# Four heads of the final attention on four row groups, with two-bank maxima and exponentials

### What does this kernel compute?

```python
def _L3_ffn_ref(X, g1, g2, Wq, Wkc, Wvc, Wo, ...):
    ...
    nx = _rmsnorm(X, g1)
    Q = (nx @ Wq.T).reshape(B, S, H, dk).transpose(0, 2, 1, 3)
    Kc = nx @ Wkc.T
    Vc = nx @ Wvc.T
    scores = jnp.einsum('bhsd,btd->bhst', Q, Kc) * scale
    attn = jax.nn.softmax(scores, axis=-1)
    out = jnp.einsum('bhst,btd->bhsd', attn, Vc)
    out = out.transpose(0, 2, 1, 3).reshape(B, S, d) @ Wo.T
    X = X + out
    nx = _rmsnorm(X, g2)
    ...
```

### What does the change do?

`attention` becomes `shared_attention`. The four heads of the queries stay on the 32 partitions where the projection leaves them, and the key projection's weights are tiled four times so that the keys appear on all four groups of 32 rows. Score matmuls contract over 32 rows of their head's group. Two heads fill two neighbouring banks, and one maximum or one exponential covers both. Three pairs of banks rotate among all these uses. The maxima are split into a bfloat16 high and low part, transposed for all heads of a batch together, and added to the scores by a two-row bfloat16 matmul per head and tile. The value matmuls write 32 columns per head, the totals come from matmuls of their own with ones as weights, into another bank. The logarithm, the reciprocal's exponential and the division are done once per batch for all heads. The score tiles `a` of the second batch are interleaved with `b` and `v` of the first. The weights come with the stage's pack, the zero-filled buffers are gone.

```diff
-def attention(k, label, n_iter, HP, dh, src, kv, n_kv, w_dram, shared_kv=False, bias=None, w_fixed=None):
...
+def shared_attention(k, label, src, w):
...
+        q, key = sb("q", [P, B, T]), sb("k", [P, B, T])
+        v = sb("v", [P, B, TT, DK4])
+        ncol, nb, row = sb("ncol", [P, B, TT, H4]), sb("nb", [P, B, TT, H4, DK4], BF16), sb("row", [P, B, T], BF16)
+        identb, onesb = sb("identb", [P, P], BF16), sb("onesb", [P, P], BF16)
+        ex = sb("ex", [P, TT, PAIRS4, 2, T])
+        inv, o = sb("inv", [P, B, T]), sb("o", [P, B, T])
+        SUMS, TOTALS = 6, 7
+        order = [("a", 0, t) for t in range(TT)] + [("th", 0, 0)]
+        for t in range(TT):
+            order += [("b", 0, t), ("a", 1, t)] + ([("v", 0, t - 1)] if t else [])
+        order += [("v", 0, TT - 1), ("th", 1, 0), ("b", 1, 0), ("w", 0, 0)]
+        for t in range(1, TT):
+            order += [("b", 1, t), ("v", 1, t - 1)]
+        order += [("v", 1, TT - 1), ("w", 1, 0)]
...
+        uses = [("p", 0, 0, 0), ("p", 1, 0, 0), ("p", 2, 0, 0)]
+        for what, c, t in order:
+            if what in "ab":
+                uses += [(what, c, t, p) for p in range(PAIRS4)]
+            elif what in ("th", "w"):
+                uses.append((what, c, t, 0))
+        turn = {use: i for i, use in enumerate(uses)}
+        def bank(what, c, t=0, p=0):
+            return 2 * (turn[what, c, t, p] % 3)
+        def readers(what, c, t=0, p=0):
+            past, pc, pt, pp = uses[turn[what, c, t, p] - 3]
+            if past == "p":
+                return (("qc0", "kc0"), ("qc1", "kc1"), ("vc0", "vc1"))[pc]
+            return ({"a": f"m{pc}.{pt}.{pp}", "b": f"e{pc}.{pt}.{pp}", "th": f"rc{pc}", "w": f"res{pc}"}[past],)
...
+            nc.gpsimd.memset(nb[:], 0.0).then_inc(filled, 1)
+            nc.gpsimd.memset(onesb[:], 1.0).then_inc(filled, 1)
+            nc.gpsimd.tensor_copy(identb[:], k.ident[:]).then_inc(filled, 1)
...
+                M(ps[:, 2 * c], w["wq"], src[:, c], start=True, stop=True).then_inc(*st.sem(f"q{c}"))
+                M(ps[:, 2 * c + 1], w["wk"], src[:, c], start=True, stop=True).then_inc(*st.sem(f"k{c}"))
+                for t in range(TT):
+                    mm = M(ps[:, 4 + c, t * DK4:(t + 1) * DK4], src[:, c, t * P:(t + 1) * P], w["wv"], start=True, stop=True)
+                mm.then_inc(*st.sem(f"v{c}"))
+            pe.wait_ge(filled, 3)
+            for what, c, t in order:
+                if what in ("a", "b"):
+                    if what == "a" and t == 0:
+                        pe.wait_ge(*st.at(f"qc{c}"))
+                        pe.wait_ge(*st.at(f"kc{c}"))
+                    elif what == "b" and t == 0:
+                        pe.wait_ge(*st.at(f"rc{c}"))
+                    tile = slice(t * P, (t + 1) * P)
+                    for p in range(PAIRS4):
+                        for reader in readers(what, c, t, p):
+                            pe.wait_ge(*st.at(reader))
+                        for i in range(2):
+                            d, at = head(2 * p + i), bank(what, c, t, p) + i
+                            if what == "a":
+                                mm = M(ps[:, at], q[d, c, tile], key[d, c], start=True, stop=True)
+                            else:
+                                M(ps[:, at], key[d, c, tile], q[d, c], start=True, stop=False)
+                        if what == "a":
+                            mm.then_inc(*st.sem(f"a{c}.{t}.{p}"))
+                    if what == "b":
+                        for p in range(PAIRS4):
+                            for i in range(2):
+                                d, at = slice(DK4 * (2 * p + i), DK4 * (2 * p + i) + 2), bank(what, c, t, p) + i
+                                mm = M(ps[:, at], onesb[d], row[d, c], start=False, stop=True, tile_position=(DK4 * (2 * p + i), 0))
+                            mm.then_inc(*st.sem(f"b{c}.{t}.{p}"))
+                elif what == "th":
+                    pe.wait_ge(*st.at(f"lo{c}"))
+                    for reader in readers(what, c):
+                        pe.wait_ge(*st.at(reader))
+                    for j in range(TT):
+                        mm = M(ps[:, bank(what, c), j * P:(j + 1) * P], nb[:, c, j].rearrange("p h n -> p (h n)"), identb[:],
+                               start=True, stop=True)
+                    mm.then_inc(*st.sem(f"th{c}.0"))
+                elif what == "v":
+                    if t == 0:
+                        pe.wait_ge(*st.at(f"vc{c}"))
+                        if c:
+                            pe.wait_ge(*st.at(f"o{c - 1}"))
+                    for at, weights in ((SUMS, v[:, c, t]), (TOTALS, k.ones[:, 0:DK4])):
+                        for p in range(PAIRS4):
+                            pe.wait_ge(*st.at(f"e{c}.{t}.{p}"))
+                            for i in range(2):
+                                mm = M(ps[head(2 * p + i), at], weights, ex[:, t, p, i], start=(t == 0), stop=(t == TT - 1),
+                                       skip_group_check=True)
+                    mm.then_inc(*st.sem(f"v{c}.{t}"))
+                else:
+                    pe.wait_ge(*st.at(f"o{c}"))
+                    for reader in readers(what, c):
+                        pe.wait_ge(*st.at(reader))
+                    M(ps[:, bank(what, c)], w["wo"], o[:, c], start=True, stop=True).then_inc(*st.sem(f"w{c}.0"))
...
+            A = nc.scalar.activation
+            for c in range(B):
+                act.wait_ge(*st.at(f"q{c}"))
+                A(q[:, c], ps[:, 2 * c], ACT.Copy).then_inc(*st.sem(f"qc{c}"))
+            for c in range(B):
+                for t, p in two:
+                    act.wait_ge(*st.at(f"b{c}.{t}.{p}"))
+                    if c:
+                        act.wait_ge(*st.at(f"v{c - 1}.{t}"))
+                    at = bank("b", c, t, p)
+                    A(ex[:, t, p], ps[:, at:at + 2], ACT.Exp, scale=SCALE).then_inc(*st.sem(f"e{c}.{t}.{p}"))
+                act.wait_ge(*st.at(f"v{c}.{TT - 1}"))
+                A(inv[:, c], ps[:, TOTALS], ACT.Ln).then_inc(*st.sem(f"ln{c}"))
+                act.wait_ge(*st.at(f"ln{c}"))
+                A(inv[:, c], inv[:, c], ACT.Exp, scale=-1.0).then_inc(*st.sem(f"inv{c}"))
...
+            def maxima(c):
+                for t, p in two:
+                    dve.wait_ge(*st.at(f"a{c}.{t}.{p}"))
+                    at = bank("a", c, t, p)
+                    V.tensor_reduce(ncol[:, c, t, 2 * p:2 * p + 2], ps[:, at:at + 2], AX, ALU.max, negate=True)\
+                        .then_inc(*st.sem(f"m{c}.{t}.{p}"))
+                if c == 0:
+                    dve.wait_ge(filled, 1)
+                dve.wait_ge(*st.at(f"m{c}.{TT - 1}.{PAIRS4 - 1}"))
+                V.tensor_copy(nb[:, c, :, :, 0], ncol[:, c]).then_inc(*st.sem(f"hi{c}"))
+                dve.wait_ge(*st.at(f"hi{c}"))
+                V.tensor_tensor(nb[:, c, :, :, 1], ncol[:, c], nb[:, c, :, :, 0], ALU.subtract).then_inc(*st.sem(f"lo{c}"))
+                dve.wait_ge(*st.at(f"th{c}.0"))
+                V.tensor_copy(row[:, c], ps[:, bank("th", c)]).then_inc(*st.sem(f"rc{c}"))
+            for c in range(B):
+                dve.wait_ge(*st.at(f"k{c}"))
+                V.tensor_copy(key[:, c], ps[:, 2 * c + 1]).then_inc(*st.sem(f"kc{c}"))
+                dve.wait_ge(*st.at(f"v{c}"))
+                V.tensor_copy(v[:, c].rearrange("p t n -> p (t n)"), ps[:, 4 + c, 0:P]).then_inc(*st.sem(f"vc{c}"))
+            for c in range(B):
+                maxima(c)
+            for c in range(B):
+                dve.wait_ge(*st.at(f"inv{c}"))
+                V.tensor_tensor(o[:, c], inv[:, c], ps[:, SUMS], ALU.mult).then_inc(*st.sem(f"o{c}"))
+                dve.wait_ge(*st.at(f"w{c}.0"))
+                V.tensor_tensor(k.y[:, c], k.y[:, c], ps[:, bank("w", c)], ALU.add).then_inc(*st.sem(f"res{c}"))
...
-        attention(k, "t7s", 1, H4, DK4, hn, hn, T, k.dram["attn4"], shared_kv=True)
+        shared_attention(k, "t7s", hn, w)
...
+                   ("wq", i["L3_ffn_Wq"].T), ("wk", np.tile(i["L3_ffn_Wkc"].T, (1, H4))), ("wv", i["L3_ffn_Wvc"].T), ("wo", i["L3_ffn_Wo"].T)]
...
-    arrays["attn4"] = np.concatenate([i["L3_ffn_" + n].T for n in ("Wq", "Wkc", "Wvc", "Wo")], axis=1)[None]
```

More of the change, by code:

```diff
@@ L889, in _ @@
                     pool.wait_ge(*st.at("saved", c, T - 1))
-def attention(k, label, n_iter, HP, dh, src, kv, n_kv, w_dram, shared_kv=False, bias=None, w_fixed=None):
+def shared_attention(k, label, src, w):
     nc, ps = k.nc, k.ps
[L901 to L909, removed]
+    SCALE = 1.0 / math.sqrt(DK4)
+    PAIRS4 = H4 // 2
     with ExitStack() as ctx:
@@ L912, in sb @@
             return ctx.enter_context(nc.sbuf_tensor(f"{label}_{name}", shape, dt))
[L914 to L967, removed]
-        block = ctx.enter_context(nc.Block())
[L970 to L989, removed]
+        q, key = sb("q", [P, B, T]), sb("k", [P, B, T])
@@ new lines, in shared_attention @@
```

(102 more changed lines are left out.)

### Where does the old version spend its time?

One profiled execution on the slowest core, in us unless ns is written; L12 is line 12 of the kernel. 1 busy time (PEld: TensorE's weight loads), 2 busy tenths in 40 slices (PEclk: granted clock), 3 DMA queues, 4 the chain that ended last, 5 costly groups with the idle time before them and its releaser, 6 DMA issues. The chain is left out here.

```text
span 4724.1 us, 82263 instructions
## 1 busy us (share of the span) xinstructions
PE 4135.0 (88%) x25322; PEld 2378.3 (50%) x25322; DVE 2861.7 (61%) x13564; ACT 2329.2 (49%) x6588; POOL 913.8 (19%) x4350
## 2 busy tenths in 40 slices
PE   6789999999999999999898999678888888888788
PEld 2247777777777777777732334222333323333223
DVE  4546666666666666666654444546666667666323
ACT  3335655555565556565533334224555544455433
POOL 0123333333333333333231000200011000000002
PEclk8889999999999999999999999768888888888889
DMA  0000000000000000000001000011112111211000
GB/s 9 24 7 2 2 2 2 2 2 2 2 2 2 2 2 2 2 2 2 20 16 46 0 1 1 29 59 43 53 46 64 54 60 52 64 45 44 14 17 5
DMA packets 48983, 94.51 MB, mean 20 GB/s; under 512 B 11440, under 2 KB 31936, under 8 KB 48288
## 3 DMA queue, kind: packets, MB, share of 16 engines
q1 hardware_dynamic: 48544, 89.24, 5.9%
HBM read 72.89 MB, written 15.39 MB: 19 GB/s over the span
## 5 line engine op out<-in xcount | busy, mean ns | idle before, releaser
L761 PE MATMUL ps<-g_h,w_p 128*128 128x128 f32 x4096 | 918.6, 306 | 0.0
L2138 ACT ACTIVATE t_ex<-ps 128x1024 f32<-128x1024 f32 (+1 forms) x480 | 471.9, 1021 | 570.8 <-PE ps L2085 557.1
L761 PEld LDWEIGHTS ps<-g_h,w_p 128*128 128x128 f32 x4096 | 618.0, 191 | 0.0
L757 PE MATMUL ps<-g_h,w_p 128*128 128x77 f32 x2048 | 456.7, 304 | 169.7 <-DVE g_h L829 141.0
L2233 DVE TENSOR_REDUCE t_ncol<-ps 128x1 f32<-128x512 f32 x768 | 486.6, 684 | 152.7 <-PE ps L2058 152.2
L825 DVE SCALAR_TENSOR_TENSOR g_used<-g_encg,g_e 128x77 f32<-128x77 f32 x3072 | 550.8, 230 | 0.0
L795 ACT ACTIVATE g_th<-ps 128x77 f32<-128x77 f32 x1024 | 241.4, 236 | 527.5 <-PE ps L757 527.5
L871 POOL TENSOR_SCALAR g_z<-g_tzr 128x1 f32<-128x1 f32 x1024 | 194.9, 190 | 1414.9 <-ACT g_tzr L804 1414.9
L757 PEld LDWEIGHTS ps<-g_h,w_p 128*128 128x128 f32 x2048 | 305.3, 188 | 305.8 <-DVE g_h L829 298.5
L776 PE MATMUL ps<-g_th,g_vrep 128*128 128x77 f32 x2048 | 456.7, 305 | 0.5 <-ACT g_th L795 0.5
L834 DVE TENSOR_REDUCE g_ntop<-ps 128x1 f32<-128x77 f32 x1024 | 244.6, 239 | 337.1 <-PE ps L776 336.3
(11 more groups left out here) (429 smaller groups left out, 6855.9 us busy)
## 6 DMA issues: line engine op xcount, KB each, us to landing
t_qst<-t_turn_q SPq DMA_DIRECT2D x288, 96.0 KB
t_kst<-t_turn_k SPq DMA_DIRECT2D x144, 96.0 KB
t_turn_q<-t_part SPq DMA_DIRECT2D x24, 384.0 KB, 2.5
t_turn_k<-t_part SPq DMA_DIRECT2D x12, 384.0 KB, 3.3
t_wf<-in_t_wf SPq DMA_DIRECT2D x6, 514.5 KB, 5.5
m_experts<-in_experts SPq DMA_DIRECT2D x1, 3072.0 KB, 13.2
t_wa<-in_t_wa SPq DMA_DIRECT2D x6, 448.0 KB, 3.3
t_wx<-in_t_wx SPq DMA_DIRECT2D x6, 448.0 KB, 4.2
```

What stands on the lines that cost most here:

```text
L757: M(att[c], w["att_h"], h[t % 2][:, c:c + 1].broadcast_to([P, S]), start=False, stop=True, skip_group_check=True).then_inc(*st.sem("att", c))
L761: return M(G[c][:, g], weights, h[t % 2][:, c:c + 1].broadcast_to([P, P]), start=False, stop=last, skip_group_check=True)
L2138: A(ex[0:kw, slot[pf, c, l, n]], ps[0:kw, at:at + 2], ACT.Exp, scale=SCALE).then_inc(*st.sem(f"{pf}e{n}", c))
```

### How long did it take before?

| what | value |
|---|---|
| time, median of three executions | 4737.11 us |
| profiled execution, its own time | 4725.9 us |
| its span, first to last instruction | 4724.1 us |
| mean granted TensorE clock, whole span | 0.929 |
| TensorE busy, 4540 to 4580 us / 4580 to 4620 us | 39.60 / 37.82 us of 40 |
| VectorE busy in the same two stretches | 12.79 / 11.82 us |
| ScalarE busy in the same two stretches | 11.39 / 10.20 us |
| granted clock in these two stretches | 1.00 / 1.00 |
| granted clock, 4500 to 4540 us / 4620 to 4660 us | 0.75 / 0.79 |
| TensorE's wait for `t7s_w` before line 1020 (ended by its DMA) | 5.7 us |
| mean exponential on 128x1024 elements (`t_ex`, line 2138) | 1021 ns |

### Did it help?

New time over old: 0.9874, so faster.

The kernel after takes 4677.48 us (median of four executions, 4676.08 to 4680.41) against 4736.73 us before (also four): ratio 0.9874, 95% interval 0.9857 to 0.9891, 59 us less. The prediction said 4687 us, within 4668 to 4706.

What follows compares the result with a forecast made beforehand. TensorE was taken to bound the attention stage, about 123 us. Chain terms of 71 us plus 6 us for clock gave 77 us; with the weight wait about 50 us saved, so 4687 us, range 4668 to 4706.

Steps and rivals of the forecast that it cites:

- the 64 value and total matmuls: Attention stage on TensorE: 32-column matmuls overlap at 0.27 us each, as elsewhere in the trace, 17 us in all.
- Row groups: Attention scores on TensorE: 64 matmuls of 32 rows overlap at 0.27 to 0.57 us each, 17 to 36 us.
- projections and copies: Start of the attention stage: projections with their copies, 8 us of the summed chain.
- first batch's maxima: Attention stage on VectorE: the first batch's eight two-bank maxima stand alone, 12 us of the chain.
- transposed maxima: Attention stage, after the first batch's maxima: transposing them, 3 us of the chain.
- interleaved part: Middle of the attention stage, where work of both batches is interleaved: 25 us of the chain.
- second transposition: Attention stage, after the interleaved part: the second transposition, 3 us of the chain.
- second batch's exponentials and values: Late attention stage: the second batch's exponentials stand alone; with the values 14 us of the chain.
- tail: End of the attention stage: last term of the chain, 6 us.
- lower clock, on top: Attention stage: a TensorE with gaps may be granted less than full clock, put at 6 us.
- Weight wait: Ahead of the attention stage: TensorE's 5.7 us wait for weights goes, 2 us given back to a longer pack load.
- The other side: Attention stage: float32 matmuls don't overlap, 64 value matmuls cost 68 us, kernel about 4765 us; chance of slower 0.02.

### Why was the prediction right?

**Main cause.** The prediction said that TensorE sets the time of the attention stage and that its matmuls would run side by side, and both held. TensorE was busy 113.0 of the stage's 126.7 us before and 57.4 of 66.6 us after (the stage is counted from the end of the norm ahead of it to the end of the last residual add). Float32 matmuls of the four heads, on row groups for the scores and on column groups for the values, run side by side. With that overlap taken away for scores and values by padding with zeros to 128 rows or columns, and the rest of the change kept, the kernel took 4747.9 us, 11 us over the 4736.7 us before, against 4677.5 us with it. The stage went from 66.6 to 137.7 us; of these 71 us, scores alone account for 30.8 us and values and totals alone for 41.0 us.

**Twice as many value matmuls cost nothing net.** The prediction priced the 64 value and total matmuls at 17 us by a form that another stage already had, 0.27 us each. They took 17.5 us, where 32 serial ones had taken 34.1 us of busy time. That the same form stood in the trace was the strongest evidence, and it held.

**Row groups: range right, reason for the upper end missed.** The prediction took 0.27 to 0.57 us for a 32-row score matmul, 17 to 36 us in all. It was 30.5 us. Four score matmuls `b` (key tokens on partitions) take 0.97 us, but those of `a` (query tokens on partitions) go in pairs, 2.33 us for four, since the banks of the second pair are freed by an exponential; TensorE is idle for 0.25 us before it. Where all three pairs of banks were free, at the start of the stage, six `a` matmuls (two records each) took 1.99 us:

```profile
4541.11 1.99 PE L984 MATMUL ps<-t7s_k,t7s_q 32*128 32x512 f32 x12
```

In the rest of the first batch the maxima, 1.22 us for a pair of heads, set the pace of `a` anyway.

**The chain.** The terms of the sum against the trace, from the first projection at 4531.5 us:

| term | predicted, us | measured, us |
|---|---|---|
| projections and copies | 8 | 9.6 |
| first batch's maxima | 12 | 10.4 |
| transposed maxima | 3 | 2.0 |
| interleaved part | 25 | 21.8 |
| second transposition | 3 | 3.4 |
| second batch's exponentials and values | 14 | 15.0 |
| tail | 6 | 3.9 |
| lower clock, on top | 6 | 0 |
| sum | 77 | 66.1 |

The stage came out 11 us shorter than the sum, and the kernel 9.5 us below the forecast of 4687 us. The largest mis-sized terms are the clock, 6 us, the interleaved part, 3 us too long, and the tail, 2 us too long; projections and maxima, 1.6 us off each way, cancel. A lower clock was granted, but its price already lies inside the measured terms; 6 us more on top was too much. Five stretches of the stage after (start and end, length, busy time and count of TensorE, its weight loads, VectorE, ScalarE and GpSimd, then the granted clock, the DMA share and GB/s):

```profile
4531.40:4541.10 9.70, 9.60 (x24) 5.47 (x24) 1.68 (x3) 1.19 (x2) 1.33 (x3) 0.54 0.00 1
4541.10:4551.50 10.40, 7.63 (x33) 2.32 (x32) 9.44 (x9) 0.00 (x0) 0.00 (x0) 0.95 0.01 2
4551.50:4557.00 5.50, 4.16 (x20) 1.70 (x20) 1.12 (x3) 1.00 (x2) 0.00 (x0) 0.50 0.00 0
4557.00:4562.00 5.00, 4.70 (x22) 2.06 (x20) 2.70 (x3) 1.91 (x4) 0.00 (x0) 0.63 0.00 0
4562.00:4567.00 5.00, 4.90 (x36) 1.52 (x36) 2.20 (x2) 1.57 (x3) 0.00 (x0) 1.00 0.00 0
```

The projections (0.54) and the start of the interleaved part (0.50, then 0.63) ran near the lower level of 1.2 GHz, the rest at or near 2.4 GHz. Before the second fall TensorE had been busy 7.63 of 10.40 us beside the maxima and had then waited for VectorE. The first `b` group at the lower level took 2.09 us where later ones take 1.14 us.

**Weight wait.** Predicted: TensorE's wait of 5.7 us for its weights goes, 2 come back. Measured: from the end of the norm to the first projection 3.5 us before and 0.6 us after, so 2.9 us went. To count all 5.7 us was too much, since 2.2 us of the wait ran beside the end of the norm. The larger pack, 221 KB against 13 KB, landed in 2.6 us against 1.6 us and cost about 0.7 us (from the start of the preceding layer's last add to the first matmul of the norm ahead of the stage, 4.78 us before and 5.49 us after).

**The other side.** The prediction put the kernel without any overlap at 4765 us; with the overlap taken away it measured 4747.9 us. It had the direction, but priced a serial matmul at 1.07 us, busy time of a group divided by its matmuls. In the timeline of before the groups overlap at their ends, so that busy time counts some stretches twice:

```profile
4542.02 1.13 PE L1039 MATMUL ps<-t7s_ka,t7s_qh 128*128 128x512 f32 x2
4542.99 1.02 PE L1053 MATMUL ps<-t7s_qh,t7s_kh 128*128 128x512 f32 x2
4543.94 1.07 PE L1059 MATMUL ps<-t7s_ex,t7s_va 128*64 128x512 f32 x2
4544.94 1.13 PE L1039 MATMUL ps<-t7s_ka,t7s_qh 128*128 128x512 f32 x2
```

By their starts one `a`, one `b` and one value matmul took 2.92 us, 0.97 us each, so the three groups, which the prediction added up to 104 us, took about 93 us (32 x 2.92, an estimate). Without the overlap but with the heads batched, four matmuls of a kind followed each other, and leaving out 24 of the value matmuls showed 0.86 us each.

**What the rest is worth.** With the overlap gone and 24 value matmuls left out, the stage was 117.1 us with 104 serial matmuls against 126.7 us before with 96. At 0.86 us each the eight extra are 6.9 us, so at equal count the rest of the change (batching, interleaving, the weight wait, fewer small transposes) is worth about 16.5 us, and the overlap the other 43.6 of the 60.1 us, an estimate from these numbers. About 10 of the 16.5 us would be the shorter serial matmul: 96 times the difference between 0.97 us, one of a kind at a time, and 0.86 us, four of a kind in a row. Why that differs was not tested. Of the rest only the interleaving was taken alone: with the batches one after the other the stage was 6.7 us longer, in the kernel with overlap. How the remainder divides stays open.

### What carries over to other kernels?

When TensorE is busy nearly all the time and the contraction is 32 rows or the output 32 columns, look whether the trace holds the same form elsewhere with records times mean far above busy. Its busy time divided by its matmuls prices the form before any change is made: 0.27 us here, and it held. For serial matmuls that alternate with others take the distance of their starts instead, 0.97 us here where the division gave 1.07 us. Place heads on row and column groups rather than padding them with zeros: four matmuls padded to 128 rows took 3.60 us, as four full ones of another stage (line 2045) did, and even twice the count of 32-column matmuls was a gain here. Then look at how many banks each overlapping set needs: a pair of banks that was freed late cut four side by side to two and two, 2.33 us instead of the 0.97 us of the other scores.

### What did the runs show of the hardware?

A narrower matmul isn't shorter: the median record of an `a` matmul took 588 ns with 32 rows and 592 ns with 128, of a `b` matmul 692 and 592 ns, and of a value matmul 592 ns with 32 columns and with 128. What differs is how far the records overlap. By their starts, four 32-column float32 matmuls took 0.88 us where four full ones took 3.43 us, nearly the whole factor of four. The two-row bfloat16 matmuls, one on each row group, overlap as well: four of them, 376 ns each, take 0.40 us. The shorter stage ran at a lower mean granted clock, 0.85 against 0.96 before.
